# A linear-attention layer in chunks: outputs one pipeline step later, and a new order of the transposes through DRAM

## The diff under test

The output product of a chunk is made in step b+2 and no longer in step b+1 (`old` is s-2), on TensorE and VectorE, and there is one step more at the end. Storing y and loading the residual x follow by one step. On the DMA queue a step now goes x out, k out, x back, a out, k back, a back; before it went a out, k out, a back, x out, k back, x back. On VectorE the transpose of x stands at the head of the step, before the first mask.

```diff
-        slots = range(FIRST_SLOT, NCH + 1)
+        slots = range(FIRST_SLOT, NCH + 2)
...
-                for s in range(FIRST_SLOT, NCH + 2):
+                for s in range(FIRST_SLOT, NCH + 3):
                     b, c, k = s - 1, s + 1, s + 9
+                    if k >= AHEAD and is_chunk(k):
+                        sp.wait_ge(d_tx, k + 1 - AHEAD)
...
+                        to_dram(tx, way_x, l_wx)
+                    if is_chunk(c):
+                        sp.wait_ge(d_tk, 2 * c + 2)
...
+                        to_dram(tk, way_k, l_wk_)
+                    if k >= AHEAD and is_chunk(k):
+                        sp.wait_ge(l_wx, 64 * (k + 1 - AHEAD))
...
+                        from_dram(way_x, xfm[(k // MC) % 3][:, :, cols(k)], l_xT[k % 2])
                     if is_chunk(b):
                         sp.wait_ge(d_ta, 2 * b + 2)
...
                         to_dram(ta, way_a, l_wa)
                     if is_chunk(c):
-                        sp.wait_ge(d_tk, 2 * c + 2)
...
-                        to_dram(tk, way_k, l_wk_)
+                        sp.wait_ge(l_wk_, 64 * (c + 1))
...
+                        from_dram_pairs(way_k, pk[c % 2], l_kT[c % 2])
                     if is_chunk(b):
                         sp.wait_ge(l_wa, 64 * (b + 1))
...
                         from_dram_pairs(way_a, afm[:, b % 2, :, :, :], l_aT[b % 2])
-                    if k >= AHEAD and is_chunk(k):
...
-                        to_dram(tx, way_x, l_wx)
-                    if is_chunk(c):
...
-                        from_dram_pairs(way_k, pk[c % 2], l_kT[c % 2])
-                    if k >= AHEAD and is_chunk(k):
...
-                        from_dram(way_x, xfm[(k // MC) % 3][:, :, cols(k)], l_xT[k % 2])
...
-                    if is_chunk(s - 2):
+                    if is_chunk(s - 3):
...
-                    b = s
                     if is_chunk(b):
...
                         load_res(b)
...
-                    new, now, old = s + 1, s, s - 1
+                    new, now, old = s + 1, s, s - 2
```

The last pair of lines stands twice, in TensorE's program and in VectorE's. In VectorE's step:

```diff
+                    if is_chunk(s + 9) and s + 9 >= AHEAD:
+                        blocks_x(s + 9)
                     if g0 >= 0:
                         phi(g0, G[0])
                     if is_chunk(new):
                         masked(new, 0)
-                    if is_chunk(s + 9) and s + 9 >= AHEAD:
-                        blocks_x(s + 9)
```

More of the change, by code:

```diff
@@ L322, in from_dram_pairs @@
                                      way.rearrange("p (g h x) -> h p g x", g=4, h=4)[h]).then_inc(done, 16)
-                for s in range(FIRST_SLOT, NCH + 2):
+                for s in range(FIRST_SLOT, NCH + 3):
                     b, c, k = s - 1, s + 1, s + 9
[L326 to L330, removed]
-                    if is_chunk(c):
-                        sp.wait_ge(d_tk, 2 * c + 2)
-                        if c >= 1:
-                            sp.wait_ge(l_kT[(c - 1) % 2], nth(c - 1))
-                        to_dram(tk, way_k, l_wk_)
[L336 to L342, removed]
                     if k >= AHEAD and is_chunk(k):
@@ L348, in _ @@
                     if is_chunk(c):
-                        sp.wait_ge(l_wk_, 64 * (c + 1))
-                        if c >= 2:
-                            sp.wait_ge(p_sd, c - 1)
-                        from_dram_pairs(way_k, pk[c % 2], l_kT[c % 2])
+                        sp.wait_ge(d_tk, 2 * c + 2)
+                        if c >= 1:
+                            sp.wait_ge(l_kT[(c - 1) % 2], nth(c - 1))
+                        to_dram(tk, way_k, l_wk_)
                     if k >= AHEAD and is_chunk(k):
@@ L363, in _ @@
                         from_dram(way_x, xfm[(k // MC) % 3][:, :, cols(k)], l_xT[k % 2])
+                    if is_chunk(b):
+                        sp.wait_ge(d_ta, 2 * b + 2)
+                        if b >= 1:
+                            sp.wait_ge(l_aT[(b - 1) % 2], nth(b - 1))
+                        to_dram(ta, way_a, l_wa)
+                    if is_chunk(c):
+                        sp.wait_ge(l_wk_, 64 * (c + 1))
+                        if c >= 2:
+                            sp.wait_ge(p_sd, c - 1)
+                        from_dram_pairs(way_k, pk[c % 2], l_kT[c % 2])
+                    if is_chunk(b):
+                        sp.wait_ge(l_wa, 64 * (b + 1))
+                        if b == 0:
+                            sp.wait_ge(g_m, 12)
+                        if b >= 2:
+                            sp.wait_ge(p_out, 2 * (b - 2) + 2)
+                        from_dram_pairs(way_a, afm[:, b % 2, :, :, :], l_aT[b % 2])
                     k = s + 11
@@ L379, in _ @@
                                      ).then_inc(l_bias, 16)
-                    if is_chunk(s - 2):
-                        q, r = rows(s - 2)
-                        sp.wait_ge(d_fin, 2 * (s - 2) + 2)
-                        sp.dma_start(y_d[q, r, :], res[(s - 2) % NR][:, :]).then_inc(l_st[(s - 2) % NR], 16)
-                    b = s
+                    if is_chunk(s - 3):
+                        q, r = rows(s - 3)
+                        sp.wait_ge(d_fin, 2 * (s - 3) + 2)
+                        sp.dma_start(y_d[q, r, :], res[(s - 3) % NR][:, :]).then_inc(l_st[(s - 3) % NR], 16)
                     if is_chunk(b):
-                        if b == 0:
+                        if b == 0 or b == 2:
                             sp.wait_ge(g_m, 12)
@@ L389, in _ @@
                             sp.wait_ge(g_bias, 1)
-                        if b == 2:
-                            sp.wait_ge(g_m, 12)
                         if b >= NR:
```

## The computation

```python
xn = layernorm(x)
q, k, v = xn @ Wq.T, xn @ Wk.T, xn @ Wv.T        # 16 heads of 64
pq, pk = elu(q) + 1, elu(k) + 1
# causal linear attention, for each row t of a sequence:
S += outer(pk[t], v[t]);  z += pk[t]
att[t] = (pq[t] @ S) / (pq[t] . z + EPS)
# complex linear layer on the halves of xn, its weights from two small tensors
ffn = concat(xr @ WR.T - xi @ WI.T + br, xr @ WI.T + xi @ WR.T + bi)
y = x + att @ Wo.T + bo + ffn
```

## Baseline

| | before |
|---|---|
| time, median of 2 runs | 1401.75 us (1398.47 to 1405.04) |
| the profiled execution: time / span of the slowest core | 1402.3 us / 1400.5 us |
| spans of the eight cores | 1382.8 to 1400.5 us |
| TensorE matmuls busy | 1229.6 us, 88% |
| VectorE busy | 953.9 us, 68% |
| ScalarE busy | 554.3 us, 40% |
| GpSimd busy | 293.6 us, 21% |
| hardware DMA queue, share of 16 engines | 60.9% |
| chain that ended last | PE 33%, DMA 25%, SPq 21%, issue 9%, DVE 8%, ACT 4% |

### Its profile

How to read it: one execution, slowest core, us unless ns; L and a number is a source line. 1 busy time by engine, 2 the same in 40 slices (tenths; PEclk the granted TensorE clock), 3 DMA queues, 4 the chain that set the end, 5 groups by cost and what they waited for, 6 DMA issues and landing times.

```text
span 1400.5 us, 25586 instructions; the slowest of 8 cores (1382.8 to 1400.5 us)
## 1 busy us (share of the span) xinstructions
PE 1229.6 (88%) x8319; PEld 585.4 (42%) x8480; DVE 953.9 (68%) x1628; ACT 554.3 (40%) x962; POOL 293.6 (21%) x196
## 2 busy tenths in 40 slices
PE   5767788999989899898999989899988989999885
PEld 2323343444444444444444444344444434444342
DVE  5876675776776677677667667577666767766563
ACT  4643343443443444344344444344344434433110
POOL 5941121221121122021111121112112202211221
PEclk9998999999999999999999999999999999999998
DMA  9956567667666766666656766666666676654464
GB/s 209 175 146 136 118 164 167 123 168 166 130 162 161 150 147 165 155 135 167 162 125 160 174 122 166 159 126 170 164 136 164 159 169 117 139 128 113 115 143 111
DMA packets 640593, 208.97 MB, mean 149 GB/s; under 512 B 518480, under 2 KB 612944, under 8 KB 639952
## 3 DMA queue, kind: packets, MB, share of 16 engines
q1 hardware_dynamic: 637648, 198.94, 60.9%
q0 software_dynamic: 2816, 8.39, 3.8%
HBM read 133.82 MB, written 81.79 MB: 154 GB/s over the span
## 4 chain that ended last, share of the span: by engine, by line
PE 33%; DMA 25%; SPq 21%; issue 9%; DVE 8%; ACT 4%; DVEq 0%
PE G L415 14%; DMA way_a<-ta 12%; SPq L321 9%; PE G L437 9%; DMA afm<-way_a 8%; SPq L309 7%; PE G L423 5%; DMA xfm<-way_x 3%; SPq L315 3%; DVE ta L682 2%; ACT esc L800 2%; DVE att L659 2%; ACT G L801 2%; PE G L433 2%; PE K L448 1%
## 5 line engine op out<-in xcount | busy, mean ns | idle before, releaser
L800 ACT ACTIVATE esc<-G 128x512 bf16<-128x512 f32 x250 | 149.2, 597 | 525.5 <-PE G L415 523.7
L289 POOL TENSOR_TENSOR res<-res,bias 128x1024 f32<-128x1024 f32 x64 | 150.4, 2351 | 872.2 <-DMA res<-x 872.2
L437 PE MATMUL G<-wo_sb,afm 128*128 128x512 bf16 x993 | 245.9, 391 | 72.5 <-DMA afm<-way_a 70.5
L415 PE MATMUL G<-xfm,wk_sb 128*128 128x512 bf16 x962 | 239.3, 391 | 36.0 <-DMA xfm<-way_x 33.0
L423 PE MATMUL G<-wv_sb,xfm 128*128 128x512 bf16 x988 | 239.6, 384 | 20.4 <-DVE res L668 6.1
L415 PE MATMUL G<-xfm,wq_sb 128*128 128x512 bf16 x975 | 236.6, 383 | 2.6 <-ACT vt L807 0.8
L631 DVE SCALAR_TENSOR_TENSOR phk<-G,esc 128x512 bf16<-128x512 f32 x124 | 84.6, 683 | 169.9 <-ACT G L801 169.7
L631 DVE SCALAR_TENSOR_TENSOR phq<-G,esc 128x512 bf16<-128x512 f32 x126 | 86.2, 684 | 147.8 <-ACT G L801 147.7
L437 PEld LDWEIGHTS G<-wo_sb,afm 128*128 128x128 bf16 x1024 | 99.1, 100 | 207.5 <-issue 102.0
L415 PEld LDWEIGHTS G<-xfm,wk_sb 128*128 128x128 bf16 x992 | 98.0, 100 | 161.0 <-issue 53.3
L640 DVE TENSOR_TENSOR sc<-C,const 128x1024 bf16<-128x1024 f32 x128 | 155.4, 1214 | 5.1 <-PE C L457 5.1
(11 more groups left out here) (75 smaller groups left out, 1064.0 us busy)
## 6 DMA issues: line engine op xcount, KB each, us to landing
xln<-x SPq DMA_DIRECT2D x64, 512.0 KB, 5.5
res<-x SPq DMA_DIRECT2D x64, 512.0 KB, 6.5
y<-res SPq DMA_DIRECT2D x64, 512.0 KB, 5.7
way_k<-tk SPq DMA_DIRECT2D x256, 64.0 KB, 3.1
pk<-way_k SPq DMA_DIRECT2D x256, 64.0 KB, 3.1
way_a<-ta SPq DMA_DIRECT2D x256, 64.0 KB, 4.4
afm<-way_a SPq DMA_DIRECT2D x256, 64.0 KB, 3.1
way_x<-tx SPq DMA_DIRECT2D x224, 64.0 KB, 2.3
```

The source lines that it names most:

```text
L289: gp.tensor_tensor(res[b % NR][:, :], res[b % NR][:, :], bias[:, :], ALU.add).then_inc(g_res, 1)
L415: mm = pe.matmul(bank[:, :], w[:, i, kc, :], xfm[m % 3][:, kc, :], start=(kc == 0), stop=(kc == 7))
L437: mm = pe.matmul(bank[:, :], afm[:, b % 2, ic // 2, :, ic % 2], wo[:, h, ic, :], start=False, stop=(ic == 7))
L800: ac.activation(esc[n % 3][:, :], bank[:, :], AF.Exp)._wait_ge(p_qk, n + 1).then_inc(a_exp, 1)
```

## Expected

TensorE was taken to set the pace, with its waits for transfers from DRAM, 70.5 + 33.0 = 103.5 us, as the ceiling of the gain (1298 us). Two thirds of it, about 68 us, gave 1335 us, range 1300 to 1382.

## Timing with the edit

Run time went down by 3.4%.

The changed kernel takes 1359.69 us (median of 11 runs, 1354.55 to 1362.40), the kernel before beside it 1406.78 us: ratio 0.9664, 95% interval 0.9638 to 0.9691. That is 3.4% or 47 us less; the forecast was 1335 us, within 1300 to 1382. The two profiled executions lie 38 us apart; they are read for where the time went, not for the size of the gain.

What follows compares the result with a forecast made beforehand.

Steps and rivals of the forecast that it cites:

- TensorE's waits for attention and for x go: TensorE, middle of the run: later use of attention and earlier fetch of x attack waits of 70.5 and 33.0 us.
- The extra step at the end costs nothing: End of the run: the added step holds only the last output, which had to wait for its round trip before too.
- The queue's floor of 17.5 to 19 us a step: DMA queue: of 20.1 us a step it stands 3.3; ta's wait goes, way_a's shrinks, leaving 17.5 to 19 us.
- Two thirds of the ceiling: Whole kernel: of at most 103.5 us of TensorE waits to gain, about 68 us was taken, giving 1335 us.
- The way to the other side, a wait for way_k before tk is overwritten: VectorE waits for way_k, delaying scores; old step stays, extra step adds 10 us: about 1412 us; no separate chance given.

## Afterwards

### Why the prediction came out as it did

The main cause of the measured 3.4% is that TensorE no longer waits for data on its way back from DRAM: 103.5 us of such waits fell to 0.7 us. Both parts are needed for it. The later output alone gave a ratio of 0.993, the new order alone 1.36 (one run), both together 0.966. The main cause that it is 47 and not 103 us is the transfer side: over 50 steps in the middle of the run the SyncE queue with its transfers needs 20.40 us a step, hardly less than the 20.64 us before, so there 69.5 us of TensorE's waiting for VectorE, which itself waits for the queue, took the place of the waits for data.

**TensorE's waits for attention and for x go: right.** Waiting for attention (afm) fell from 70.5 to 0.4 us, for x (xfm) from 33.0 to 0.3 us.

**The extra step at the end costs nothing: right, and better than that.** At the end, from the store of y in step 53 on (the variable s), the kernel gained 18.4 us (15 to 16 by marks on VectorE). It fits the 19.8 us that TensorE waited for afm there in the kernel before. So the last steps gave about as much as the 50 steps in the middle. Up to step 3 it was 7.3 us (3 to 11 by the other marks); that piece was not followed further.

**The queue's floor of 17.5 to 19 us a step: the step that failed.** The forecast took 20.1 us a step, of which the queue stands 3.3, let the wait for ta go and the one for way_a shrink, and kept the rest as it was. The two waits did so: 212.4 fell to 39.2 us. But it put the wait for x to land at nothing. x out now follows three transfers of 512 KB and lands in 4.6 us instead of 2.3 (with the three moved behind it, 2.3 again), and the queue stands 112.0 us for it. Its average was also too kind, since it mixed in the short steps at the end, where 61.2 of the 116.4 us for ta lay. In the 50 middle steps the queue stood 2.83 us of 20.64 before and 2.20 of 20.40 after, and the rest, issuing, grew from 17.81 to 18.20: of 141.7 us of standing 31.8 were saved, and nearly 20 of these went into longer issues. Over the whole run issuing x out grew from 115.2 to 157.6 us and issuing x back fell from 185.4 to 153.8 us (timeline added up).

That the queue's standing is the kernel's time was shown with only half of the residual load made, and the number and order of issues the same: in the 50 middle steps the wait for x to land fell from 106.0 to 74.8 us and the steps took 33.8 us less, while the rest of the queue's step stayed at 18.20 us. The ratio fell to 0.9462, which is 28.5 us of 1411 against the change itself.

**Two thirds of the ceiling: too much.** It was 47 of 103.5 us, 45%. Of the profiled difference of 38 us, the 50 steps in the middle hold 12 (up to 20 by other marks), where 73.9 us of the 103.5 had lain. Two thirds was a choice and not worked out; that the result lies in the range is owed in part to the range's width. The ceiling also priced the waits alone. The granted clock rose too, from 0.973 to 0.989: before, behind a wait of 2.37 us for attention, the clock stood at the lower of its two levels (0.50, which is 1.2 GHz, from 687.4 to 690.8 us), and eight matmuls took 2.84 us instead of 1.89. How much of the 47 us this is was not separated.

**The way to the other side, a wait for way_k before tk is overwritten: it came, and did not matter.** The forecast gave this, with 1412 us, as its strongest rival. VectorE waits 141.1 us for it, and TensorE stands 74.9 us for VectorE. With two tk tiles this wait disappeared and the ratio stayed at 0.967, while VectorE waited 83.2 us at the next tile, ta. What is late is the queue: in the middle 50 steps it stands for landings alone, 0.5 us for VectorE.

Two ways of moving the large transfers did not close the gap. Issued after k out on the same queue, they took the wait for x away (112.0 to 2.0 us) and made x back's issue grow from 153.8 to 367.9 us; the two shortest of four runs, 1414 and 1419 us, were 0.99 of the kernel before. Issued by ScalarE they gave 1.0039 of the time before: x back on SyncE's queue took 7.2 us to issue while they ran, and the queue stood 94.7 us for VectorE's transpose of x, VectorE 141.1 us for way_k's landing. There the single tk tile does close a loop; the same with two tk tiles was not run. The Trainium skill, DMA: Bandwidth & Descriptors, section Issuing engines are not separate DMA queues, says that transfers begun by different engines run on the same 16 DMA engines and interleave, and that starting them from several engines saves only the starting engine's time for initiating them. This case agrees as far as x back goes, which took 7.2 us beside the other queue's transfers and 7.6 us behind the same transfers on its own; the kernel saved nothing.

The ways themselves are the dear part: with the large transfers on their own queue, the rest of the hardware-issued traffic moved 104.56 MB in 611,728 packets and took 42.5% of the engines' span, while 94.38 MB in 25,920 packets took 21.5%. That is 0.41% of the span for each MB against 0.23%. The Trainium skill's DMA: Bandwidth & Descriptors, section Specifications, asks for transfers of at least 512 B for full rate; the profile agrees in direction, 518,480 of the changed kernel's 640,593 packets being smaller. A floor below which the step can't go on this traffic was not measured, and no run changed the ways' packets.

### What to carry to other kernels

Before counting a wait as gain, add up the serial queue that feeds it, issues and standing together: if that sum is near the step's length, relaxing the deadline moves the wait and saves little, except in stretches where the step is short. When an order of transfers is changed, look at what now stands right ahead of each small transfer whose landing is waited for. Where a wait reappears at the next buffer once the first is doubled, look at what the one waited for waits for itself: if that is no engine, as for the queue here, more buffers won't mend it; if it is, as with the large transfers on ScalarE, a loop may be closed.

### What the runs showed of the hardware that was not expected

Issuing a transfer is no fixed price. Four fetches of 64 KB (xfm from way_x) occupied the queue for 3.0 us when they were issued about 8 us after the last of the large transfers, and for 7.2 to 7.6 us while three 512 KB transfers were under way, also when those had been issued on ScalarE's queue. A shorter wait in the list of waits can so hide in longer issues, and the two have to be read together. Halving one 512 KB load took about 28.5 us off the whole run, 0.45 us for each of the 64 loads.
